# An addition of one moved from VectorE to ScalarE, and two gate products joined, in an interleaved recurrence

**Profile.** How to read it: one execution, slowest core, us unless ns; L and a number is a source line. 1 busy time by engine, 2 the same in 40 slices (tenths; PEclk the granted TensorE clock), 3 DMA queues, 4 the chain that set the end, 5 groups by cost and what they waited for, 6 DMA issues and landing times. The chain is left out here.

```text
span 5161.3 us, 205574 instructions
## 1 busy us (share of the span) xinstructions
PE 4635.3 (90%) x83379; PEld 2823.6 (55%) x83380; DVE 4434.7 (86%) x14688; ACT 2938.2 (57%) x7179; POOL 2391.1 (46%) x2240
## 2 busy tenths in 40 slices
PE   5999999999999999988899999999889999997878
PEld 3555555555555555555555555555555555554454
DVE  5888888899989999999999898999888888885847
ACT  3666666655555565555556555655556666664040
POOL 5666666534434444433344444444336666663000
PEclk7999999999999999999999999999999999998988
DMA  3111011100000000000000000000010000100000
GB/s 128 36 38 37 11 40 45 35 7 30 20 22 17 21 20 18 30 7 23 7 30 21 21 20 18 30 7 30 7 35 22 29 31 20 32 8 11 2 9 12
DMA packets 106829, 127.31 MB, mean 25 GB/s; under 512 B 55014, under 2 KB 87480, under 8 KB 98872
## 3 DMA queue, kind: packets, MB, share of 16 engines
q1 hardware_dynamic: 105788, 114.34, 6.9%
q10 hardware_dynamic: 124, 0.03, 0.0%
HBM read 91.28 MB, written 23.07 MB: 22 GB/s over the span
## 5 line engine op out<-in xcount | busy, mean ns | idle before, releaser
L1640 POOL TENSOR_TENSOR t<-t 128x1024 f32<-128x1024 f32 x192 | 454.2, 2366 | 886.3 <-DVE t L962 886.3
L1647 POOL TENSOR_TENSOR t<-t 128x1024 f32<-128x1024 f32 x192 | 453.5, 2362 | 845.9 <-DVE t L962 845.9
L614 PE MATMUL banks<-Wvo,xq 128*32 128x512 f32 x6144 | 820.4, 602 | 4.1 <-ACT Vw L1354 2.1
L1277 ACT ACTIVATE ge<-banks 128x2 f32<-128x2 f32 x1024 | 176.3, 172 | 809.7 <-PE banks L531 808.6
L1354 ACT COPY Vw<-banks 128x512 f32<-128x512 f32 x768 | 450.0, 586 | 315.0 <-PE banks L614 309.6
L1655 POOL TENSOR_TENSOR t<-t,rnorm 128x1024 f32<-128x1024 f32 x192 | 365.5, 1904 | 411.6 <-DVE rnorm L94 409.3
L957 DVE TENSOR_TENSOR t<-banks,rl 128x1024 f32<-128x1024 f32 x384 | 468.2, 1219 | 73.3 <-ACT sq L1309 46.9
L531 PE MATMUL banks<-h,lent 128*32 128x64 f32 (+7 forms) x8192 | 328.1, 231 | 212.4 <-DVE h L943 206.5
L531 PEld LDWEIGHTS banks<-h,lent 128*32 128x32 f32 x8192 | 171.0, 108 | 616.4 <-DVE h L943 579.7
L1335 ACT COPY KT<-banks 64x512 f32<-64x512 f32 x768 | 445.4, 580 | 42.6 <-PE banks L579 29.7
L962 DVE TENSOR_TENSOR t<-banks,rl 128x1024 f32<-128x1024 f32 x384 | 466.2, 1214 | 0.0
(11 more groups left out here) (345 smaller groups left out, 10064.7 us busy)
## 6 DMA issues: line engine op xcount, KB each, us to landing
Wqk<-in_L_ffn_Wqkv SPq DMA_DIRECT2D x24, 1024.0 KB, 5.1
Wvo<-wvo_kept SPq DMA_DIRECT2D x18, 1024.0 KB, 5.5
rl<-tables SPq DMA_DIRECT2D x24, 512.0 KB, 3.6
W<-in_L_ffn_W SPq DMA_DIRECT2D x24, 341.0 KB
tables<-tables SPq DMA_DIRECT2D x6, 1024.0 KB, 8.4
wvo_kept<-Wvo SPq DMA_DIRECT2D x6, 1024.0 KB, 6.0
v_kept<-Vw SPq DMA_DIRECT2D x24, 256.0 KB, 2.4
Vw<-v_kept SPq DMA_DIRECT2D x24, 256.0 KB, 2.6
```

The source lines that it names most:

```text
L614: last = pe.matmul(vp[WIN * hq:WIN * hq + WIN, :], c.xq[n % 4][:, WIN * w:WIN * w + WIN], c.Wvo[stage % 2][:, hq, :], start=True, stop=True)
L1640: pool.tensor_tensor(t1, t1, t2[:, :], ALU.add).then_inc(s.q_sum, 1)
L1647: pool.tensor_tensor(t1, t1, t2[:, :], ALU.add).then_inc(s.k_sum, 1)
```

**Old kernel.**

| what | value |
|---|---|
| median of 3 runs | 5163.46 us (5162.13 to 5171.67) |
| the profiled execution | 5163.14 us, span 5161.3 us |
| granted TensorE clock, mean | 0.976 |
| TensorE busy | 4635.3 us, 90% |
| VectorE busy | 4434.7 us, 86% |
| ScalarE busy | 2938.2 us, 57% |
| first and last start of the line-930 addition, 1024 of them | 979.4 and 3848.9 us |

**Task.**

```python
def step(carry, inp):
    h, c, n = carry
    xi_t, xf_t, xg_t, xo_t = inp
    i_t = jax.nn.sigmoid(xi_t + h @ Wih)
    f_t = jax.nn.sigmoid(xf_t + h @ Wfh)
    g_t = jnp.tanh(xg_t + h @ Wgh)
    o_t = jax.nn.sigmoid(xo_t + h @ Woh)
    c_t = f_t * c + i_t * g_t
    n_t = f_t * n + i_t * jnp.exp(g_t @ Weg + beg)
    h_t = o_t * (c_t / n_t)
    return ((h_t, c_t, n_t), h_t)
```

**Change tried.** The addition of one to the exponentials of the three sigmoid gates becomes a ScalarE operation, right behind the exponentials in ScalarE's queue. The values tanh, exponential, c and n lie side by side in one tensor z, and one VectorE operation of eight columns multiplies them with the input and forget gates; the sum of its two halves goes back into z.

```diff
@@ tensor_program, recur
-            last = pe.matmul(ge[x, at + B:at + 2 * B], c.Weg[:, x], c.ge[:, 0, :], ...)
+            last = pe.matmul(ge[x, at + B:at + 2 * B], c.Weg[:, x], c.z[:, 0, 0, :], ...)
@@ vector_program, recur
-        dve.wait_ge(s.es_ready, k + 1)
-        dve.tensor_scalar(sums, c.es[:, :], 1.0, None, ALU.add).then_inc(s.plus_one, 1)
         dve.wait_ge(s.plus_one, k + 1)
-        dve.reciprocal(sigmas, sums).then_inc(s.gates_ready, 1)
+        dve.reciprocal(sigmas, c.sums[:, :]).then_inc(s.gates_ready, 1)
         dve.wait_ge(s.gates_ready, k + 1)
-        dve.tensor_tensor(c.fcn[:, :, :], c.cn[:, :, :], both(sigmas[:, B:2 * B]), ALU.mult)
         dve.wait_ge(s.ex_ready, k + 1)
-        dve.tensor_tensor(ig, c.ge[:, :, :], both(sigmas[:, 0:B]), ALU.mult).then_inc(s.ig_done, 1)
-        dve.wait_ge(s.ig_done, k + 1)
-        dve.tensor_tensor(c.cn[:, :, :], ig, c.fcn[:, :, :], ALU.add).then_inc(s.c_done, 1)
+        dve.tensor_tensor(parts[:, :, :, :], c.z[:, :, :, :], sigmas[:, 0:2 * B].rearrange("p (q b) -> p q b", b=B).unsqueeze(2).to_broadcast([P, 2, 2, B]),
+                          ALU.mult).then_inc(s.parts_done, 1)
+        dve.wait_ge(s.parts_done, k + 1)
+        dve.tensor_tensor(c.z[:, 1, :, :], parts[:, 0, :, :], parts[:, 1, :, :], ALU.add).then_inc(s.c_done, 1)
         dve.wait_ge(s.c_done, k + 1)
-        dve.reciprocal(rn, c.cn[:, 1, :])
-        dve.tensor_tensor(c.oc[:, :], c.cn[:, 0, :], sigmas[:, 2 * B:], ALU.mult).then_inc(s.rn_done, 1)
+        dve.reciprocal(rn, c.z[:, 1, 1, :])
+        dve.tensor_tensor(c.oc[:, :], c.z[:, 1, 0, :], sigmas[:, 2 * B:], ALU.mult).then_inc(s.rn_done, 1)
@@ scalar_program, recur_g
-        act.activation(c.ge[:, 0, :], ge[:, at:at + B], ACT.Tanh).then_inc(s.tg_ready, 1)
+        act.activation(c.z[:, 0, 0, :], ge[:, at:at + B], ACT.Tanh).then_inc(s.tg_ready, 1)
@@ scalar_program, recur
         act.activation(c.es[:, :], sb[:, to:to + 3 * B], ACT.Exp, scale=-1.0).then_inc(s.es_ready, 1)
+        act.wait_ge(s.es_ready, k + 1)
+        act.activation(c.sums[:, :], c.es[:, :], ACT.Identity, bias=c.ones[:, 0:1]).then_inc(s.plus_one, 1)
         act.wait_ge(s.e_done, k + 1)
         if k:
-            act.wait_ge(s.ig_done, k)
-        act.activation(c.ge[:, 1, :], ge[:, at + B:at + 2 * B], ACT.Exp).then_inc(s.ex_ready, 1)
+            act.wait_ge(s.parts_done, k)
+        act.activation(c.z[:, 0, 1, :], ge[:, at + B:at + 2 * B], ACT.Exp).then_inc(s.ex_ready, 1)
```

More of the change, by code:

```diff
@@ L476, in __init__ @@
         self.tg_ready, self.es_ready, self.ex_ready = sem("tg_ready"), sem("es_ready"), sem("ex_ready")
-        self.plus_one, self.gates_ready, self.ig_done, self.c_done, self.rn_done, self.h_ready = (
-            sem("plus_one"), sem("gates_ready"), sem("ig_done"), sem("c_done"), sem("rn_done"), sem("h_ready"))
+        self.plus_one, self.gates_ready, self.parts_done, self.c_done, self.rn_done, self.h_ready = (
+            sem("plus_one"), sem("gates_ready"), sem("parts_done"), sem("c_done"), sem("rn_done"), sem("h_ready"))
 GATES = ("g", "i", "f", "o")
-SUMS, SIGMAS, IG, RN = 480, 488, 496, 504
+SIGMAS, RN = 488, 504
 def tensor_program(pe, c, s):
@@ L540, in recur @@
         for x in strips:
-            last = pe.matmul(ge[x, at + B:at + 2 * B], c.Weg[:, x], c.ge[:, 0, :], start=False, stop=True, skip_group_check=True)
+            last = pe.matmul(ge[x, at + B:at + 2 * B], c.Weg[:, x], c.z[:, 0, 0, :], start=False, stop=True, skip_group_check=True)
         last.then_inc(s.e_done, 1)
@@ L897, in vector_program @@
     d = bank[:, 3584:4096]
-    t2, sq = c.t2, c.sq
+    t2, sq, parts = c.t2, c.sq, c.parts
     def heads(a):
@@ L918, in recur @@
         t, i = divmod(k, P)
[L919 to L923, removed]
+        sigmas, rn = d[:, SIGMAS:SIGMAS + 6], d[:, RN:RN + B]
         if k == 0:
@@ L1717, in pool_program @@
     pool.memset(c.floor[:, 2 * HEADS:], 1e-5).then_inc(s.cleared, 1)
-    pool.memset(c.cn[:, :, :], 0.0).then_inc(s.zeroed, 1)
+    pool.memset(c.z[:, :, :, :], 0.0).then_inc(s.zeroed, 1)
     pool.memset(c.h[1][:, :, :], 0.0).then_inc(s.zeroed, 1)
@@ L1972, in main_phase @@
         c.h = [sb(f"h{i}", [P, B, P]) for i in range(2)]
-        c.ge, c.es, c.oc = sb("ge", [P, 2, B]), sb("es", [P, 3 * B]), sb("oc", [P, B])
-        c.cn, c.fcn = sb("cn", [P, 2, B]), sb("fcn", [P, 2, B])
+        c.z, c.parts = sb("z", [P, 2, 2, B]), sb("parts", [P, 2, 2, B])
+        c.es, c.sums, c.oc = sb("es", [P, 3 * B]), sb("sums", [P, 3 * B]), sb("oc", [P, B])
         c.bank = ps("banks", [P, 8 * 512])
```

**Predicted.** VectorE was taken to pace most of the 1024 recurrence steps, with TensorE capping the gain. Half the steps at 0.26 us and half at 0.04 make 154 us, of which 83 counted: 5163 - 83 = 5080 us, range 5010 to 5140.

**After the run.** The edit cost 7.2% of the run time.

| what | before | after |
|---|---|---|
| median | 5165.57 us (4 runs) | 5536.28 us (4 runs, 5529.78 to 5541.45) |
| ratio, 95% interval | | 1.0716 (1.0697 to 1.0734) |
| the profiled execution's span | 5161.3 us | 5527.9 us |
| VectorE busy | 4434.7 us, 86% | 4631.6 us, 84% |
| TensorE busy | 4635.3 us, 90% | 4700.6 us, 85% |

A forecast was written before the change was run, and what follows sets the result against it.

The forecast's parts named there:

- a step in which VectorE comes late: Recurrence step with long other work in between on VectorE; claimed to end about 0.26 us earlier.
- strongest way to slower: ScalarE's addition and later line-1290 exponential cost 0.05 us a step more than VectorE saves; near 5215 us; slower: chance 0.09.
- Hardly longer than the four-column one: VectorE's joined eight-column product against the four-column one; dropping the forget product was to save 0.07 us.
- The addition on ScalarE: Addition of one behind line 1286's exponentials: about 0.18 us plus some 0.05 us of waiting, taking 0.19 us off VectorE.
- waiting ones: Recurrence steps in which VectorE waits for ScalarE's exponentials; claimed to gain little, about 0.04 us each.
- TensorE's own work: TensorE, 90% busy, caps the gain; somewhat over half of 154 us was to get through, 83 us.
- the 0.19 us for the addition: VectorE's addition of one, start to start, 2610.35 to 2610.54; part of a late step's 0.26 us.

**Why the prediction was wrong.**

The prediction was 5080 us, between 5010 and 5140, and faster; the time is 5536.28 us, 7.2% slower.

**The main cause.** Joining the two products puts both of them into SBUF, and the sum that follows then reads two tensors from SBUF. Before, one of its inputs lay in PSUM. On VectorE such a sum, when it starts within an elementwise operation of GpSimd, doesn't finish until that operation has ended: 343 of 1024 sums were long and ended 14 to 26 ns after one, and the mean rose from 162 to 555 ns, 402 us in all. With that one sum made by an operation that reads one input, and all else as changed, the kernel took 5113.82 us. In the kernel before, with the input gate's product written to SBUF and nothing else done, it took 5573.15 us. The cause is shown from both sides. The longer wait for ScalarE, 217.9 us against 37.4 us before, is not the cause: it is still 185.1 us in the kernel that took 5113.82 us. TensorE's mean granted clock was 0.976 before and 0.963 after the change, and 0.973 in the kernel that took 5113.82 us, where only an operation of VectorE is other than in the change; so the lower clock went along with the loss and was not its cause.

The Trainium skill states this on the page "SBUF — State Buffer", in the section "Who interferes with whom": a VectorE instruction with two SBUF inputs contends with a GpSimd instruction that reads SBUF, the port pair that they share is an exclusive lock, and the order in which they issue decides which of them is blocked. The trace agrees: sums with two SBUF inputs took 1323 ns in the mean where they began within an elementwise GpSimd operation and 166 ns elsewhere, and before, with one input in PSUM, 162 ns in both places.

**The step that failed.** The prediction took two operations of a step away, so that a step in which VectorE comes late was to end 0.26 us earlier, and let every other operation keep its duration. It priced the eight-column product and put any lengthening of the sum behind it at nothing, without asking where that sum's operands now lie; the sum grew by 393 ns a step in the mean (555 - 162). Its strongest way to slower, 5215 us by a longer chain through ScalarE, was another mechanism than the one that acted. The trace of the kernel before held the warning. Line 101, part of a normalization, reads two SBUF tensors, and in the timeline it stands beside a GpSimd operation:

```profile
2602.55 1.05 POOL L1672 TENSOR_TENSOR probs<-probs,rinv 128x512 f32<-128x512 f32 x1
...
2602.61 1.04 DVE L101 SCALAR_TENSOR_TENSOR nv<-ssq,floor 128x40 f32<-128x40 f32 x1
```

Forty columns took 1.04 us and ended at 2603.65, when GpSimd's operation had ended at 2603.60. The view of line 101 gives minimum, median and maximum of the same operation in ns, and the median is 0.20 us:

```profile
L101 DVE SCALAR_TENSOR_TENSOR nv<-ssq,floor x194: 188/202/1351, 76.0 to 4731.8; 128x40 f32<-128x40 f32 x194
```

**The joined product: right.** "Hardly longer than the four-column one": 163 against 160 ns. It was forecast to free 0.07 us in a step in which VectorE comes late; alone, with a one-input sum, it brought 47.7 us, 0.047 us a step over all 1024.

**The addition on ScalarE: right for late steps, wrong for waiting ones.** It was put at about 0.18 us and takes 300 ns. The Trainium skill's page "ScalarE: Activation LUTs", section "What ACT_TABLE_LOAD costs", gives about 280 ns and 0.833 ns a column for an operation whose bias is a pointer, which would be 285 ns for six columns as an estimate; the trace's 300 ns is near it.

For a step in which VectorE waits for ScalarE, the prediction let 0.17 us pass between the end of the exponentials, at 2610.18, and the start of VectorE's addition, at 2610.35, and so expected the longer way over ScalarE to leave such a step about 0.04 us shorter. That step was misread: VectorE was not waiting in it but busy with other work, which ended at 2610.43. The line is from the timeline of the kernel before:

```profile
2609.21 1.22 DVE L1025 TENSOR_REDUCE mx<-banks 128x16 f32<-128x1024 f32 x1
```

Counted from the starts and ends in the traces, in 182 of the 1024 steps before the change the exponentials ended after VectorE's operation ahead of the step, and in these the addition began 0.03 us (the median) and the reciprocal 0.23 us after that end. With the addition alone moved to ScalarE, VectorE waits so in 723 steps, and the reciprocal begins 0.37 us after the exponentials' end. So the move lengthens a waiting step by 0.13 us and makes most steps waiting ones. A step's work on VectorE, from its first start to the end of h, fell from 1.32 to 1.12 us, 0.20 us where 0.19 us was forecast. The two work against each other, and alone the addition gave 4.7 us, within the noise; that they cancel so nearly is an inference from these counts, and no run separates them.

**The size of the gain without the collision: too large.** The forecast was 83 us: half of all steps at 0.26 us and half at 0.04 us, 154 us, of which TensorE's own work was to let through somewhat over half. Measured with the one-input sum: 52.4 us. The term that was too large is the 0.19 us for the addition in half of the steps: with the addition on ScalarE 301 of 1024 steps are still late, and the others wait. That 5113.82 us would have lain within the predicted range, 5010 to 5140 us, is luck in part: of a late step's 0.26 us the forecast gave 0.19 to the addition and 0.07 to the joined product, and measured it is 4.7 us against 47.7.

**What to carry to other kernels.**

Before two results are put side by side, ask of every later operation that reads them how many of its tensors now lie in SBUF, and whether GpSimd works at the same time. On a VectorE path that sets the pace beside a busy GpSimd, leave one operand in PSUM, or use an operation with a single input: here the same sum as a reduction cost 162 ns everywhere. Such waiting is no idle time in a profile; it shows as a small operation whose mean is far above its median. And before a handover between two engines is read from a timeline, see that the receiving engine was idle: the 0.17 us above was VectorE's own earlier work, and the handover was 0.03 us.

**What the runs showed of the hardware that was not expected.**

- A four-column sum of 0.16 us took up to 2.18 us, since it waited for a GpSimd operation of 2.35 us. GpSimd's operations are long and the sums short, so the wait is set by what is left of GpSimd's operation: 1.16 us in the mean (1323 - 162 ns) over the 344 sums that met one.
- It is not always VectorE that is held. In the kernel before, 46 operations of lines 92, 87, 93 and 101, with two inputs in SBUF, began at most 6 ns after a GpSimd operation of line 1672; they kept their usual 0.20 us, and GpSimd's operation took 1.11 us where its median is 1.05 us. All 182 others of the normalization that began within an elementwise GpSimd operation, 7 ns or more after its start, ended only behind it. In these lines the first VectorE operation is not held, and the second is:

```profile
126.94 1.11 POOL L1672 TENSOR_TENSOR probs<-probs,rinv 128x512 f32<-128x512 f32 x1
126.94 0.20 DVE L92 TENSOR_TENSOR ntmp<-rnorm 128x40 f32<-128x40 f32 x1
127.18 0.93 DVE L93 SCALAR_TENSOR_TENSOR ntmp<-ntmp,nv 128x40 f32<-128x40 f32 x1
```

- A reduction over two halves in SBUF, eight columns in and four out, is as short as an addition of four columns, 162 ns, and 465 of them that began within GpSimd operations were not held up.
- VectorE's busy share fell from 86% to 84% while the wait grew by 402 us: the waiting is counted as busy time, and the longer span hides it in the share.
